# Order of a graph visit and a transpose turn inside the steps of the Q and K passes

**Trace summary.** One profiled execution on the slowest core, in us unless ns is written; L12 is line 12 of the kernel. 1 busy time (PEld: TensorE's weight loads), 2 busy tenths in 40 slices (PEclk: granted clock), 3 DMA queues, 4 the chain that ended last, 5 costly groups with the idle time before them and its releaser, 6 DMA issues.

```text
span 1378.2 us, 19997 instructions
## 1 busy us (share of the span) xinstructions
PE 1318.5 (96%) x7389; PEld 1140.6 (83%) x7389; DVE 868.4 (63%) x1784; ACT 595.7 (43%) x909; POOL 450.3 (33%) x344
## 2 busy tenths in 40 slices
PE   5899999999999999999999999999999989999996
PEld 4788777778888888868889999788888879899985
DVE  5764489876666645657665312676767567776672
ACT  3333355556555545454434222433232223555652
POOL 1000255655655556655633212021211101111211
PEclk9999999999999999999999999999999998999998
DMA  7443566678777766675755664432323126888883
GB/s 217 167 164 127 168 205 192 202 180 275 226 225 196 252 173 188 193 222 166 203 155 174 186 218 158 145 118 88 129 76 118 43 77 225 241 246 262 234 264 57
DMA packets 85009, 246.48 MB, mean 179 GB/s; under 512 B 16715, under 2 KB 31402, under 8 KB 84924
## 3 DMA queue, kind: packets, MB, share of 16 engines
q1 hardware_dynamic: 46588, 138.31, 30.2%
q0 software_dynamic: 20912, 69.79, 21.4%
q10 hardware_dynamic: 17424, 37.25, 7.3%
HBM read 181.38 MB, written 63.93 MB: 178 GB/s over the span
## 4 chain that ended last, share of the span: by engine, by line
PE 79%; DVE 11%; ACT 5%; DMA 2%; issue 2%; ACTq 0%; POOLq 0%; SPq 0%; DVEq 0%
PE acc L2368 8%; PE acc L2369 8%; PE acc L2371 8%; PE mB L2267 2%; PE acc L2505 2%; PE acc L2506 2%; PE acc L2504 2%; PE mB L2268 2%; PE acc L2634 2%; PE acc L2636 2%; PE acc L2635 2%; ACT W L1866 2%; DVE lns L1199 1%; PE tp L2610 1%; DVE W L1111 1%
## 5 line engine op out<-in xcount | busy, mean ns | idle before, releaser
L2368 PE MATMUL acc<-W,xh_all 128*128 128x512 f32 x640 | 254.5, 398 | 1.2 <-DVE W L1026 1.2
L2369 PE MATMUL acc<-W,xh_all 128*128 128x512 f32 x640 | 249.6, 390 | 0.0
L777 POOL DMA_INDIRECT W<-h_d,edge_cols x170 | 171.3, 1007 | 181.3 <-PE mB L2268 138.9
L2371 PE MATMUL acc<-W,xl_all 128*128 128x512 f32 x640 | 197.6, 390 | 0.0
L1866 ACT ACTIVATE W<-W,edge_cols 128x500 fp32r<-128x500 f32 x170 | 106.4, 702 | 153.8 <-PE mB L2268 125.6
L766 POOL TENSOR_TENSOR xl_all<-raw,xh_all 128x1024 fp32r<-128x1024 f32 x40 | 96.6, 2415 | 200.6 <-ACT xh_all L1802 199.9
L1111 DVE SCALAR_TENSOR_TENSOR W<-W,edge_cols 128x500 fp32r<-128x500 f32 x170 | 156.6, 974 | 0.0
L2368 PEld LDWEIGHTS acc<-W,xh_all 128*128 128x128 f32 x640 | 120.2, 188 | 25.7 <-DVE W L1026 1.6
L2371 PEld LDWEIGHTS acc<-W,xl_all 128*128 128x128 f32 x640 | 120.1, 188 | 25.8
L2369 PEld LDWEIGHTS acc<-W,xh_all 128*128 128x128 f32 x640 | 120.4, 188 | 23.5
L1185 DVE SCALAR_TENSOR_TENSOR za<-acc,bias 128x1024 f32<-128x1024 f32 x30 | 36.7, 1224 | 83.0 <-PE acc L2371 82.8
(11 more groups left out here) (433 smaller groups left out, 3351.2 us busy)
## 6 DMA issues: line engine op xcount, KB each, us to landing
wraw<-in_L_ffn_w_dram SPq DMA_DIRECT2D x32, 512.0 KB
raw<-xT_d SPq DMA_DIRECT2D x30, 512.0 KB, 4.5
za<-in_L_ffn_w_dram SPq DMA_DIRECT2D x16, 512.0 KB
zn<-in_L_ffn_w_dram SPq DMA_DIRECT2D x16, 512.0 KB
xT_d<-ot ACTq DMA_DIRECT2D x10, 512.0 KB, 2.6
qT_d<-ot ACTq DMA_DIRECT2D x10, 512.0 KB, 4.7
kT_d<-ot ACTq DMA_DIRECT2D x10, 512.0 KB, 4.6
raw<-kT_d SPq DMA_DIRECT2D x10, 512.0 KB, 3.5
```

Of the source, the lines that this page charges most:

```text
L777: nc.gpsimd.indirect_dma_start(rows_at(v, k).bitcast(F32), None, h2_d[:, :], bass.IndirectOffsetOnAxis(ap=src_t[:, c:c + 1].bitcast(U32), ...
L2368: pe.matmul(to, xh[u][:, xk], slot_hi(s, 512 * h, 512 * h + 512), start=k == 0, stop=False)
L2369: pe.matmul(to, xh[u][:, xk], slot_lo(s, 512 * h, 512 * h + 512), start=False, stop=False)
L2371: last = pe.matmul(to, xl[u][:, xk], slot_hi(s, 512 * h, 512 * h + 512), start=False, stop=k == KD - 1)
```

**Starting point.**

| what | before |
|---|---|
| time, median of 3 runs | 1378.34 us (1376.51 to 1382.59) |
| profiled execution | 1379.86 us, its span 1378.2 us |
| TensorE busy | 1318.5 us, 96% |
| VectorE / ScalarE / GpSimd busy | 63% / 43% / 33% |
| chain that ended last | TensorE 79%, VectorE 11%, ScalarE 5% |
| the 20 turns of Q and K (L2254) | first starts at 176.5 us, last group at 453.8 us |
| TensorE busy from 176.5 to 453.8 us | 271.48 of 277.30 us, granted clock 1.00 |

**Computes.**

```python
xn = _layernorm(x, axis=-1)                      # 1250 x 1024
# graph part
h2 = sigmoid(xn @ wenc.T + benc) @ conv_weight   # 500 wide
msgs = h2[src] * edge_weight[:, None]            # 21250 edges, sorted by dst
agg = segment_sum(msgs, dst, 1250)
# mixer part
Q = _ln(xn @ Wq + bq, gq, betaq)
K = _ln(xn @ Wk + bk, gk, betak)
V = _ln(xn @ Wv + bv, gv, betav)
phi_K = tanh(K @ Wfk + bfk) + 1.0
```

**Patch.** In a step whose predecessor is a Q or K step, the visit moves from behind the sixth chunk to behind the fourth, and the turn from behind the fifth chunk to behind the sixth. In all other steps the visit stays behind the sixth. The other engines' programs are untouched.

```diff
-                    if k == 4 and n > 0 and kind_of(n - 1) in TURNS:
+                    if v is not None and k == (3 if kind_of(n - 1) in TURNS else 5):
+                        visit(v)
+                    if k == 5 and n > 0 and kind_of(n - 1) in TURNS:
                         turn(n - 1)
-                    if v is not None and k == 5:
-                        visit(v)
```

**Forecast.** TensorE was taken to bound the Q and K steps (busy 271.48 of 277.30 us). With 2.1 us more in each of 17 steps, the removed waits already counted, 36 us were added: 1414 us, most likely 1397 to 1427.

**Effect.** The edit cost 3.4% of the run time.

| what | before | after |
|---|---|---|
| time, median | 1378.53 us (1376.51 to 1382.59, 4 runs) | 1425.99 us (1423.96 to 1429.53, 4 runs) |
| span of the profiled execution | 1378.2 us | 1424.2 us |
| first turn to last turn of Q and K | 276.6 us | 324.6 us |
| TensorE busy in the stretch of Q and K | 271.48 of 277.30 us | 290.68 of 325.30 us |
| granted clock in that stretch | 1.00 | 0.96 |

The ratio is 1.0335 (95% interval 1.0318 to 1.0352): slower by 47.5 us. From the first to the last turn of Q and K it is 48 us, so all of it arises there; the rest of the kernel takes as long as before.

A forecast was written before the change was run, and what follows sets the result against it.

The forecast's parts named there:

- Main cause: Q and K steps on TensorE: the moved visit waits for its last three groups' low parts, made only behind the norm.
- The loop: Q and K steps: visit end, turn, scaling, high parts, input split, norm, low parts, last products; 16.8 to 17.9 us against 14.6.
- The first wait alone: Inside the moved visit, first step: it ends near 381.0, not 379.6; 1.4 us idle, about 2.3 where the norm comes later.
- the sum: Q and K steps: 2.1 us more in each of 17 steps, waits for the normed tile already gone, 36 us in all.
- The gain of the later turn: Q and K steps: the turn, about 3.6 us later, can remove TensorE's waits for the normed tile, 7.5 us in all.
- the 2.1 us: Time added to each of 17 Q and K steps, the waits for the normed tile already gone from it.
- The strongest rival: Q and K: VectorE and ScalarE find slack, visit hardly waits, 7.5 us go, 1371 us; faster by over 0.5%: chance 0.04.

**Why the prediction was right, and where it fell short.**

**Main cause, predicted and shown.** The visit, moved behind the fourth chunk, needs five low parts of gathered rows (what is left of a row when its high part is taken off); VectorE makes only two ahead of the norm and three behind it. TensorE, whose order is fixed, waits in the middle of the visit: its idle time there is 34.6 us in all and 1.74 us in a K step, and the products behind it go at VectorE's pace, so that a K visit takes 4.68 us instead of 2.27. With both pieces left where the change puts them, but all five low parts made ahead of the norm, the time fell from 1425.99 to 1381.03 us and a K step from 16.95 to 14.53.

**The loop, predicted and shown in its length.** The first wait alone would be 1.4 us in a step, by the prediction. It added that the later turn delays scaling, high parts, input split, square and norm, so that the next low parts are late too, and summed this loop to 16.8 to 17.9 us. A K step took 16.95 us. In Q two steps at full clock took 16.3 us, a little under that, and one 17.8, of which 1.4 us have another cause (VectorE held up beside GpSimd, below) that the sum did not have. With the turn left behind the fifth chunk the loop is one chunk shorter: 15.75 us, and 1402.46 us for the whole kernel. This is also why the two moves don't add up: the visit alone costs 23 us, the turn alone gains 9, both together cost 47.

**The gain of the later turn, predicted as gone.** It was put at 7.5 us, the waits for the normed tile. They did go, and with the turn moved alone the kernel took 1369.76 us, 9.4 us less than before. In the full change nothing of this is seen, as the loop sets the step.

**Where the sum fell short: the step's size and the clock.** The prediction added 2.1 us in each of 17 steps, 36 us, and forecast 1414 us; the measured time is 12 us above that and only 1 us inside the upper end of the range, 1427. Two terms are behind this.

The first is the 2.1 us. The prediction's own loop, 16.8 to 17.9 us against 14.6, gives 2.2 to 3.3 us in a step and 37 to 56 us in all, and it names no reason for going below that. With the clock at 1.00 throughout (the waits filled with unused transposes) the time from the first to the last turn was 38.9 us above before, 2.3 us for each of the 17 steps. That 36 us came so near to this is in part luck: the middle of its loop would have given 47 us, the measured total, with no clock in it.

The second is the clock, which the sum put at nothing: it took each product behind a wait at full speed. In six steps of the change the granted clock was 0.83 to 0.91 on average, with stretches at half clock: 0.50 from 192 to 194 us, the lower level of 1.2 GHz, right behind a gap of 2.55 us. With the waits filled the clock stayed at 1.00, these six steps were 9.2 us shorter together and no other step changed by more than 0.1 us; the kernel took 1415.08 us, 10.9 less. The lost share of the six steps adds up to more, 12 us (0.09 of 18.7, 19.3, 18.7 and 19.5, 0.17 of 20.2 and 0.10 of 17.7). The products behind a wait lie on the loop (two chunks stand between visit and turn), so most of their slower clock is paid, but not all. The Trainium skill, page "TensorE: Matmul & The Clock Gate", section "Part 1: The HAM clock gate (the "warmup" mystery)", has TensorE fall from 2.4 to 1.2 GHz when it idles; by that rule, the trace agrees in the two levels, though the clock fell behind some of the gaps here and not behind others.

**The strongest rival, that the engines find slack.** It said that VectorE and ScalarE would have the low parts ready earlier in the longer step, with 1371 us. They did find idle time (ScalarE waits 8.00 us for one turn), but before the turn, where it is of no use: all that follows hangs on the turn.

**What to carry to other kernels.**

Before a piece of side work is moved ahead on the engine that bounds the kernel, look at where its inputs stand in the other engines' orders: the two orders are one choice, and here the mixed pairs lost 23 to 47 us while the matched pairs stood at 1370 to 1381 us (matched are the norm first with the visit behind the sixth chunk, and all low parts first with the visit behind the fourth). Where the piece's end also starts the chain that makes its next input, walk the chain once round; its length, not the first wait, is the new step. Idle time in a trace can understate such a wait, as the work behind it may go at the other engine's pace: compare the whole piece, from its first product to the next work, with what it took before. Gaps on TensorE can also cost the clock behind them: here 9 of 48 us.

**What the runs showed that was not expected.**

The clock fell behind short gaps, and not behind all of them. A single gap of 2.55 us was followed by products of 0.62 us, and a stretch at 0.50; a gap of 1.55 us in a later Q step was followed by 0.50 too (318 to 320 us). Behind gaps of 1.57 and 1.59 us in the two steps before that one, and of 1.74 us in each of seven K steps, the clock stayed at 1.00. So the length of one gap does not tell here whether the clock falls, and no run shows what does.

VectorE's low parts take longer beside GpSimd's subtraction. Two take 1.38 us in a K step after, three 2.03; but in a Q step of the change, from the timeline:

```profile
203.48 3.52 DVE L1111 SCALAR_TENSOR_TENSOR W<-W,edge_cols 128x500 fp32r<-128x500 f32 x2
203.62 2.85 POOL L766 TENSOR_TENSOR xl_all<-raw,xh_all 128x1024 fp32r<-128x1024 f32 x1 [4.82 <-ACT xh_all L1802]
```

Two took 3.52 us, and ended about half a microsecond after GpSimd's operation was over at 206.5; the visit then waited 1.32 us before its second group already. The norm began at 206.92, though the square root that it needs was ready at 205.47, and this 1.4 us lies on the loop: the Q steps with this second wait take 17.75 us at full clock, those without it 16.33. Five low parts took 5.48 and 5.89 us in the two runs that make them first, which also leaves Q steps of 16.2 us in the first of these (the change with all five ahead of the norm) and is the likely reason why it stayed above 1369.76 us. All this is read from the coincidence in the traces, and no run took GpSimd's operation away. The Trainium skill, page "SBUF — State Buffer", section "SBUF: two separate sides", says that VectorE and GpSimd share a pair of ports as an exclusive lock, also for a VectorE operation with two inputs in SBUF beside a GpSimd operation that reads SBUF, and that the later of the two "fully blocks"; by that rule, the trace agrees.
